# Performer's end: the first half's norm a batch sooner, the second half's blocks in front of the first half's down products

## The chip, the cores and the metric

The kernel runs on one core of one Trainium2 chip. The metric is the device time of one execution in microseconds. A profile is one execution recorded by the hardware profiler; times in it count from the start of the span.

## The reference

The program is a two-layer decoder on x of 8 batches, 128 tokens and 128 features, all in float32. The change touches the first sublayer alone, a Performer encoder with a feed-forward part. Its reference, cut to what matters:

```python
attn_out = jnp.einsum('bnhd,hdo->bno', num / den[..., None], Wo)
out1 = _layernorm(x + attn_out, ln1_g, ln1_b)      # norm 1
h = jax.nn.elu(out1 @ W1 + b1)                     # 128 -> 512 features
ffn_out = h @ W2 + b2                              # 512 -> 128, "down"
return _layernorm(out1 + ffn_out, ln2_g, ln2_b)    # norm 2
```

The result is added to the residual x. A cross attention over 16 heads follows it, then a mixture of experts and the second layer.

## The kernel before, in words

The work of each engine is written out by hand, in the order in which it is to run; engines wait for one another by semaphores. The stage `stage_performer` ends with a barrier of all engines, and `stage_cross0` starts behind it with a norm of the residual, with values from the context on TensorE (PE), and with a masked copy of the keys on GpSimd (POOL, L851).

The eight batches (tokens of one batch lie on the 128 partitions) go through a loop of `slot(n)`. In a slot PE projects batch n+1 (L491), transposes batch n-1's attention (L538), multiplies keys and values of n+1 (L511), transposes the query features of n (L520), multiplies the output matrix for n-1 (L546) and computes the numerators and denominators of n (L529, L531). VectorE (DVE) does `shift_q(n+1)` (L420 to L427), `take_kv(n+1)` (L432, L434), `divide(n)` (L443 to L448) and `add(n-1)` (L454), which adds the attention to `xhat`. ScalarE (ACT) squares, exponentiates and evicts.

The feed-forward part works on two halves of four batches, h = 0 and 1. The steps of one half:

- Norm 1 on DVE: `statistics` (L632, L636), then POOL's `rsqrt` of the variance (L610, L612), then `scale` (L647) and `shift` (L661). `LATE` is 6, so the statistics of the first half stand in slot 5 and its scale and shift in slot 6.
- PE `turn` transposes the half (L706), ACT `turned` evicts it to `xT` (L766).
- Four hidden blocks f = 0 to 3, 128 features each: PE `hidden` (L713) writes one PSUM bank; ACT `positive` is the relu (L771), DVE `negative` the minimum with 0 (L669), ACT `exp` (L776) its exponential, and DVE `gather` (L674) adds the two parts into `hT`, one quarter of the down products' input.
- PE opens the half's output bank with the `bias` (L725) and the residual by an identity product (`stream`, L719), and `down` (L733) adds four products for each f. The trace counts two passes for each product of this kind, so one f is eight passes.
- Norm 2 on DVE, from the output bank: `statistics`, POOL's `rsqrt`, `scale`, `shift` into the residual `xres`.

The keys of the next stage are computed here, too: two products on PE (L745) and two evictions on ACT (L785). ACT and DVE take their work strictly in the order written, and so a relu in front of an exponential, or statistics in front of a gather, hold back what is behind them.

The waits that the change turns on are of this form; `hmr` counts the negatives, `hTr` the gathers, `o1` the shifts of norm 1:

```python
def turn(pe, h, bank):
    pe.wait_ge(o1, h + 1)
def down(pe, h, first, end):
    for f in range(first, end):
        pe.wait_ge(hTr, PFB * h + f + 1)
```

Of the kernel before, what the change touches and what calls it, by code (L numbers as in the profile page):

```python
# [15 lines left out]
HB = NB // 2  # L16
# [17 lines left out]
PFB = PF // P  # L34
BANK, Y_BANK = ((3, 2, 3, 2), (1, 3, 2, 0)), (6, 7)
# [291 lines left out]
def performer_queries(nc, S, ctx, L):  # L327

    sem, psum, xres, xhat, xT, ident = S.sem, S.psum, S.xres, S.xhat, S.xT, S.ident
# [4 lines left out]
    def sb(name, shape, dt=F32):  # L334
# [9 lines left out]
    kvz, kfe, kfr, q_in, sqr, red, dq_in, qmx, qto, dqs, qex, qft, qfte, kv_in, kvr, num_in, rdn, nrm, att_in, atte, wo_in, xo = (  # L344
        sem(n) for n in (
            "b_zeros", "b_kf_exp", "b_kf", "b_q_psum", "b_sq", "b_diag", "b_dq_psum", "b_qmax", "b_qtot",
            "b_qe", "b_qf", "b_qfT_psum", "b_qfT", "b_kv_psum", "b_kv", "b_num_psum", "b_rden", "b_att",
            "b_attT_psum", "b_attT", "b_wo_psum", "b_x"))


    QF0, AT0, NR0, XO0 = 2, 3, 2, 1
    H0, LATE = HB - 1, NB - 2
    ffn_pool, ffn_act, ffn_dve, ffn_pe = performer_ffn(S, L)
# [62 lines left out]
    def queries_dve(dve):  # L416
        def shift_q(n, j):
            dd = psum[:, 2:4, :].rearrange("p a (h m) -> p (a h) m", m=PM)
            dve.wait_ge(sqr, n + 1)
            dve.tensor_reduce(diag[:, j], sq[:, j].rearrange("p (h d) -> p h d", h=PH), AX.X, ALU.add).then_inc(red, 1)  # L420
            dve.wait_ge(dq_in, n + 1)
            dve.tensor_reduce(qmax[:, j], dd, AX.X, ALU.max).then_inc(qmx, 1)
            dve.wait_ge(red, n + 1)
            dve.wait_ge(qmx, n + 1)
            dve.tensor_tensor(qtot[:, j], diag[:, j], qmax[:, j], ALU.add).then_inc(qto, 1)
            dve.wait_ge(qto, n + 1)
            dve.tensor_tensor(qe[:, j].rearrange("p (h m) -> p h m", h=PH), dd,  # L427
                              qtot[:, j, :, None].broadcast_to([P, PH, PM]), ALU.subtract).then_inc(dqs, 1)

        def take_kv(n, j):  # L430
            dve.wait_ge(kv_in, n + 1)
            dve.tensor_copy(kvb[:, j].rearrange("p (a q) n -> p a (q n)", a=2), psum[:, 4:6, 0:KQ * VA])  # L432
            for a in range(2):
                m = dve.tensor_copy(kvd[a * PM:(a + 1) * PM, j, a * VA:(a + 1) * VA],  # L434
                                    psum[a * PM:(a + 1) * PM, 5, (KQ - 1) * VA:KQ * VA])
            m.then_inc(kvr, 1)

        def divide(n, j):
            dve.wait_ge(num_in, (n + 1) * NUMS)
            two = psum[:, 4:6, 0:NQ7 * VA].rearrange("p a (q n) -> p a q n", n=VA)  # L440
            last_ = psum[:, 6, 0:2 * VA].rearrange("p (a n) -> p a n", n=VA)
            r2 = rden[:, j, 0:2 * NQ7].rearrange("p (a q) -> p a q", a=2)
            dve.reciprocal(r2, two[:, :, :, PD])  # L443
            dve.reciprocal(rden[:, j, 2 * NQ7:], last_[:, :, PD]).then_inc(rdn, 1)
            dve.wait_ge(rdn, n + 1)
            dve.tensor_tensor(att[:, j].rearrange("p (q a d) -> p a q d", a=2, d=PD)[:, :, 0:NQ7], two[:, :, :, 0:PD],
                              r2[:, :, :, None].broadcast_to([P, 2, NQ7, PD]), ALU.mult)
            dve.tensor_tensor(att[:, j, 2 * NQ7 * PD:].rearrange("p (a d) -> p a d", a=2), last_[:, :, 0:PD],  # L448
                              rden[:, j, 2 * NQ7:, None].broadcast_to([P, 2, PD]), ALU.mult).then_inc(nrm, 1)

        def add(n, bank=7):
            x = xhat[:, one(n), :].rearrange("p o d -> p (o d)")
            dve.wait_ge(wo_in, n + 1)
            dve.tensor_tensor(x, psum[:, bank, 0:D], x, ALU.add).then_inc(xo, 1)  # L454

        def slot(n, j):
            shift_q(n + 1, 1 - j)
            take_kv(n + 1, 1 - j)
            if n == LATE - 1:
                dve.wait_ge(xo, HB + XO0)  # L460
                ffn_dve.statistics(dve, 0, 0, xhat[:, 0:HB])
            if n == LATE:
                ffn_dve.scale(dve, 0, 0, xhat[:, 0:HB])
                ffn_dve.shift(dve, 0, 0)
            divide(n, j)
            if n:
                add(n - 1)

        dve.wait_ge(kvz, 1)
        shift_q(0, 0)  # L470
        take_kv(0, 0)
        for n in range(NB - 1):
            slot(n, n % 2)
        ffn_dve.negative(dve, 0, 0)
        divide(NB - 1, 1)
        ffn_dve.gather(dve, 0, 0)
        ffn_dve.negative(dve, 0, 1)
        add(NB - 2)
        ffn_dve.gather(dve, 0, 1)
        add(NB - 1, 6)  # L480
        dve.wait_ge(xo, NB + XO0)
        ffn_dve.finish(dve)
# [104 lines left out]
def performer_ffn(S, L):  # L587

    sem, psum, xres, xhat, xT, ident = S.sem, S.psum, S.xres, S.xhat, S.xT, S.ident
# [8 lines left out]
    st, mvr, eps_, rs, scaled, o1, tp, o1T, h_in, hrr, hmr, her, hTr, y_in, xb, xr = (  # L598
        sem(n) for n in (
            "f_stats", "f_mv", "f_var_eps", "f_rstd", "f_scaled", "f_out1", "f_tp", "f_out1T",  # L600
            "f_h_psum", "f_hr", "f_hm", "f_he", "f_hT", "f_y_psum", "f_x_b", "f_x"))

    def half(h):
        return slice(HB * h, HB * h + HB)
# [23 lines left out]
    class ffn_dve:  # L628
# [48 lines left out]
        @staticmethod  # L677
        def finish(dve):
            y0, y1 = (psum[:, bank].rearrange("p (b d) -> p b d", b=HB) for bank in Y_BANK)
            ffn_dve.statistics(dve, 1, 1, xhat[:, half(1)])  # L680
            ffn_dve.scale(dve, 1, 1, xhat[:, half(1)])
            ffn_dve.shift(dve, 1, 1)
            for f in range(2, PFB):
                ffn_dve.negative(dve, 0, f)
            for f in range(2, PFB):
                ffn_dve.gather(dve, 0, f)
            dve.wait_ge(y_in, 1)
            ffn_dve.statistics(dve, 2, 0, y0)
            ffn_dve.negative(dve, 1, 0)
            for f in range(1, PFB):  # L690
                ffn_dve.negative(dve, 1, f)
                ffn_dve.gather(dve, 1, f - 1)
            ffn_dve.gather(dve, 1, PFB - 1)
            ffn_dve.scale(dve, 2, 0, y0)
            dve.wait_ge(y_in, 2)
            ffn_dve.statistics(dve, 3, 1, y1)
            ffn_dve.scale(dve, 3, 1, y1)
            ffn_dve.shift(dve, 2, 0)
            ffn_dve.shift(dve, 3, 1)

    class ffn_pe:
# [36 lines left out]
        @staticmethod  # L738
        def finish(pe):
            for f in range(2, PFB):  # L740
                pe.wait_ge(hmr, f - 1)
                ffn_pe.hidden(pe, 0, f, BANK[0][f])
            pe.wait_ge(S.in_x0, 16 * 10)
            for h in range(2):
                pe.matmul(psum[:, 4 + h], S.x0w[:, 1], S.ctxT[:, h * HALF:(h + 1) * HALF], start=True, stop=True  # L745
                          ).then_inc(S.k_psum, 1)
            pe.wait_ge(L["in_row"], 80)
            ffn_pe.bias(pe, 0)
            ffn_pe.stream(pe, 0)
            ffn_pe.down(pe, 0, 0, 2)  # L750
            ffn_pe.bias(pe, 1)
            ffn_pe.turn(pe, 1, 0)
            ffn_pe.stream(pe, 1)
            ffn_pe.hidden(pe, 1, 0, BANK[1][0])
            for f in range(1, 3):
                pe.wait_ge(hmr, f + 2)
                ffn_pe.hidden(pe, 1, f, BANK[1][f])
            ffn_pe.down(pe, 0, 2, PFB)
            ffn_pe.hidden(pe, 1, 3, BANK[1][3])
            ffn_pe.down(pe, 1, 0, PFB)  # L760

    class ffn_act:
# [15 lines left out]
        @staticmethod  # L778
        def finish(act):
            for f in range(2, PFB):  # L780
                ffn_act.positive(act, 0, f)
            act.wait_ge(S.in_x0, 16 * 10)
            for h in range(2):
                act.wait_ge(S.k_psum, h + 1)
                act.activation(S.x0kT[:, h * HALF:(h + 1) * HALF], psum[:, 4 + h], ACT.Identity, bias=S.x0cols[:, 1:2]  # L785
                               ).then_inc(S.kT_made, 1)
            ffn_act.turned(act, 1, 0)
            for f in range(2, PFB):
                ffn_act.exp(act, 0, f)
            ffn_act.positive(act, 1, 0)  # L790
            for f in range(1, PFB):
                ffn_act.positive(act, 1, f)
                ffn_act.exp(act, 1, f - 1)
            ffn_act.exp(act, 1, PFB - 1)

    return ffn_pool, ffn_act, ffn_dve, ffn_pe
# [1308 lines left out]
```

## Time and profile before

| what | value |
|---|---|
| median of 3 runs | 707.49 us (707.3 to 708.85) |
| the profiled execution | 708.73 us |
| its span, first to last instruction | 706.9 us |
| mean granted clock of TensorE | 0.918 |
| PE busy | 601.1 us, 85% |
| DVE busy | 470.9 us, 67% |
| ACT busy | 327.3 us, 46% |

The profiled execution is 1.83 us longer than its span, since launch and end lie around it. The granted clock is a share of full speed: 1.00 is 2.4 GHz and 0.50 is 1.2 GHz. Busy shares are means over stages that differ, so the place of the change has to be read in the timeline of each engine.

### The profile page before, as it was taken

How to read it: one execution, taken by the hardware profiler on the slowest of the kernel's cores; microseconds unless marked ns; L12 is line 12 of the kernel's file. 1: busy time of each engine (PE TensorE's matmuls, PEld its weight loads, DVE VectorE, ACT ScalarE, POOL GpSimd, SP SyncE). 2: the span in 40 equal slices, each digit the busy share in tenths (PEclk: the TensorE clock that was granted, in tenths of full speed). 3: DMA queues.
4: the chain of work that ended last, by engine and by line, in shares of the span. 5: the costliest groups of instructions: out<-in, count | busy, mean ns of one | idle time of the engine just before them, and what ended most of it. 6: DMA issues, size and time to landing. Idle time of an engine off the chain costs nothing. (4 is left out here: it accounts for less than half of the span.)

```text
span 706.9 us, 9045 instructions
## 1 busy us (share of the span) xinstructions
PE 601.1 (85%) x3213; PEld 349.4 (49%) x3213; DVE 470.9 (67%) x1020; ACT 327.3 (46%) x515; POOL 95.9 (14%) x96
## 2 busy tenths in 40 slices
PE   4998899989598997899994869898998988987776
PEld 3343477766355554466664234343544434344435
DVE  2476465664748885444447587887979779782864
ACT  2333344544246552422220637576576666743640
POOL 1001222200165421000002000110101111001010
PEclk9999699999979999799997789999999999998655
DMA  9000000000030001301105000000000000000000
GB/s 307 7 0 0 1 1 2 1 2 0 1 90 2 1 2 28 137 17 30 30 0 149 28 0 1 0 1 1 0 1 0 1 0 1 0 0 1 1 0 31
DMA packets 11000, 15.50 MB, mean 22 GB/s; under 512 B 2768, under 2 KB 7760, under 8 KB 10704
## 3 DMA queue, kind: packets, MB, share of 16 engines
q1 hardware_dynamic: 10960, 14.97, 6.7%
q8 instruction: 24, 0.39, 0.2%
q14 instruction: 16, 0.13, 0.1%
HBM read 14.44 MB, written 0.52 MB: 21 GB/s over the span
## 5 line engine op out<-in xcount | busy, mean ns | idle before, releaser
L1590 PE MATMUL psum<-l_xnT,l_wqkv 128*128 128x512 f32 x96 | 52.8, 663 | 7.2 <-ACT l_q L1483 6.2
L1406 DVE TENSOR_TENSOR l_r<-l_r,l_t 128x1024 f32<-128x1024 f32 x48 | 57.1, 1218 | 0.1
L1313 POOL TENSOR_TENSOR rstd<-rstd,nhalf 128x4 f32<-128x4 f32 x16 | 25.0, 1563 | 229.1 <-DVE rstd L1350 229.1
L1406 DVE TENSOR_TENSOR l_t<-l_q 128x1024 f32<-128x1024 f32 (+1 forms) x32 | 55.4, 1751 | 0.4 <-ACT l_q L1483 0.4
L1483 ACT ACTIVATE l_q<-psum,l_cols 128x512 f32<-128x512 f32 x48 | 32.0, 682 | 43.7 <-PE psum L1590 43.7
L1078 ACT ACTIVATE m_sg<-psum 128x512 f32<-128x512 f32 x32 | 19.0, 597 | 59.4 <-PE psum L1176 59.4
L1112 DVE TENSOR_TENSOR m_fT<-m_sg,psum 128x512 f32<-128x512 f32 x32 | 21.9, 687 | 32.8 <-ACT m_sg L1078 32.8
L1355 DVE TENSOR_SCALAR xhat<-l_x,mv,rstd 128x128 f32<-128x128 f32 x64 | 17.8, 341 | 28.4 <-ACT l_x L1508 27.0
L1175 PE MATMUL psum<-xT,m_wg 128*128 128x512 f32 x64 | 34.7, 626 | 1.5 <-DVE m_fT L1112 1.5
L1590 PEld LDWEIGHTS psum<-l_xnT,l_wqkv 128*128 128x128 f32 x96 | 18.7, 208 | 32.5 <-issue 18.9
L1184 PEld LDWEIGHTS psum<-m_wd,m_fT 128*128 128x128 f32 x256 | 30.8, 192 | 6.7 <-issue 6.7
L862 DVE TENSOR_REDUCE x_max<-psum 128x4 f32<-128x512 f32 x32 | 21.9, 685 | 18.0 <-PE psum L969 18.0
L1176 PE MATMUL psum<-xT,m_wu 128*128 128x512 f32 x64 | 33.6, 607 | 0.0
L851 POOL TENSOR_TENSOR x_km<-x0kT,headmask 128x2048 f32<-128x2048 f32 x8 | 29.7, 3714 | 28.4 <-PE psum L969 26.9
L922 ACT ACTIVATE x_e<-x_e 128x512 f32<-128x512 f32 x32 | 20.2, 630 | 28.8 <-DVE x_e L864 28.8
L969 PE MATMUL psum<-x_km,x_qT 128*128 128x512 f32 x64 | 32.3, 594 | 0.9 <-issue 0.9
L1639 PEld LDWEIGHTS psum<-l_wm,l_g 128*128 128x128 f32 x256 | 29.8, 192 | 3.8 <-issue 3.8
L1184 PE MATMUL psum<-m_wd,m_fT 128*128 (+1 forms) x256 | 30.8, 275 | 0.0
L1630 PE MATMUL psum<-l_xnT,l_wf 128*128 128x512 f32 x64 | 30.1, 614 | 0.7
L1639 PE MATMUL psum<-l_wm,l_g 128*128 128x128 f32 x256 | 29.9, 275 | 0.0
L1514 ACT ACTIVATE l_g<-psum,l_cols 128x512 f32<-128x512 f32 x32 | 22.0, 687 | 15.7 <-PE psum L1630 15.7
L1595 PE MATMUL psum<-l_q,l_minus_turn 128*128 128x512 f32 x48 | 25.6, 616 | 2.2 <-ACT l_q L1493 2.1
(263 smaller groups left out, 1276.7 us busy)
## 6 DMA issues: line engine op xcount, KB each, us to landing
l_wqkv<-in_lwqkv_dram SPq DMA_DIRECT2D x4, 384.0 KB, 5.2
m_wg<-in_mwg_dram SPq DMA_DIRECT2D x8, 128.0 KB, 2.3
m_wu<-in_mwu_dram SPq DMA_DIRECT2D x8, 128.0 KB, 2.4
m_wd<-in_mwd_dram SPq DMA_DIRECT2D x1, 1024.0 KB, 7.0
l_wf<-in_lwf_dram SPq DMA_DIRECT2D x4, 256.0 KB, 5.5
l_wm<-in_lwm_dram SPq DMA_DIRECT2D x1, 1024.0 KB, 7.5
xres<-in_x_dram SPq DMA_DIRECT2D x1, 512.0 KB, 3.8
p_wkT<-in_pwkT_dram SPq DMA_DIRECT2D x1, 512.0 KB, 4.2
```

The source lines that it names most:

```text
L851: pool.tensor_tensor(km[:, n % 2], kT[:, None, n * P:(n + 1) * P].broadcast_to([P, XH, P]), S.headmask[:, :, None].broadcast_to([P, XH, P] ...
L969: pe.matmul(psum[:, k], qT[:, n * P:(n + 1) * P], km[:, j, k * XHC:(k + 1) * XHC].rearrange("p h n -> p (h n)"), start=True, stop=True).th ...
L1175: pe.matmul(psum[:, h], wg[:, j, fb * P:(fb + 1) * P], xT[:, h * HALF:(h + 1) * HALF], start=True, stop=True)
L1176: pe.matmul(psum[:, 2 + h], wu[:, j, fb * P:(fb + 1) * P], xT[:, h * HALF:(h + 1) * HALF], start=True, stop=True).then_inc(gu, 1)
L1184: m = pe.matmul(psum[:, 4 + 2 * j + h, q * P:(q + 1) * P], fT[:, j, 2 * fb + h, q * P:(q + 1) * P], wd[:, one(e * MFB + fb), :].rearrange( ...
L1313: pool.tensor_tensor(S.rstd[:, h], S.rstd[:, h], S.nhalf[:, 0:HB], ALU.pow).then_inc(N.rstd, 1)
L1406: dve.tensor_tensor(out, x, y, op).then_inc(ham, 1)
L1483: act.activation(Q[:, h, 2 * (c_ % 2), KQV[c_ // 2]], psum[:, Q_BANK[n]], ACT.Identity, bias=cols[:, l, LQB + c_:LQB + c_ + 1]).then_inc(q ...
L1590: pe.matmul(psum[:, Q_BANK[n]], wqkv[:, l, ORDER[n]], xnT[:, h], start=True, stop=True).then_inc(q_in, 1)
L1595: pe.matmul(psum[:, Q_BANK[X_AT[n]]], turn_[:], Q[:, u % 2, 3, KQV[n]], start=False, stop=True, skip_group_check=True).then_inc(red, 1)
L1630: pe.matmul(psum[:, 4 + f % 3], wf[:, l, f * P:(f + 1) * P], xnT[:, h], start=True, stop=True).then_inc(h_in, 1)
L1639: m = pe.matmul(psum[:, 7, k * P:(k + 1) * P], gT[:, h, f, k * P:(k + 1) * P], wm[:, l * LFB + f], start=False, stop=(f == LFB - 1 and k = ...
```

## The change

The first half's statistics move to the head of slot 5, in front of batch 6's `shift_q`, and its scale and shift from slot 6 to slot 5, behind batch 6's `take_kv`. In the tail PE takes bias, transposes, residual and the first two hidden blocks of the second half in front of the first half's bias, residual and down products; the hidden blocks 2 and 3 stand between the first half's two pairs of down groups. ACT and DVE are reordered to match. Nothing is added or removed.

```diff
         def slot(n, j):
+            if n == LATE - 1:
+                dve.wait_ge(xo, HB + XO0)
+                ffn_dve.statistics(dve, 0, 0, xhat[:, 0:HB])
             shift_q(n + 1, 1 - j)
             take_kv(n + 1, 1 - j)
             if n == LATE - 1:
-                dve.wait_ge(xo, HB + XO0)
-                ffn_dve.statistics(dve, 0, 0, xhat[:, 0:HB])
-            if n == LATE:
                 ffn_dve.scale(dve, 0, 0, xhat[:, 0:HB])
                 ffn_dve.shift(dve, 0, 0)
             divide(n, j)
...
             ffn_dve.statistics(dve, 1, 1, xhat[:, half(1)])
             ffn_dve.scale(dve, 1, 1, xhat[:, half(1)])
+            ffn_dve.negative(dve, 0, 2)
             ffn_dve.shift(dve, 1, 1)
-            for f in range(2, PFB):
-                ffn_dve.negative(dve, 0, f)
-            for f in range(2, PFB):
-                ffn_dve.gather(dve, 0, f)
+            ffn_dve.negative(dve, 0, 3)
+            ffn_dve.gather(dve, 0, 2)
+            ffn_dve.negative(dve, 1, 0)
+            ffn_dve.gather(dve, 0, 3)
+            ffn_dve.negative(dve, 1, 1)
+            ffn_dve.gather(dve, 1, 0)
+            ffn_dve.negative(dve, 1, 2)
+            ffn_dve.gather(dve, 1, 1)
+            ffn_dve.negative(dve, 1, 3)
             dve.wait_ge(y_in, 1)
             ffn_dve.statistics(dve, 2, 0, y0)
-            ffn_dve.negative(dve, 1, 0)
-            for f in range(1, PFB):
-                ffn_dve.negative(dve, 1, f)
-                ffn_dve.gather(dve, 1, f - 1)
-            ffn_dve.gather(dve, 1, PFB - 1)
+            ffn_dve.gather(dve, 1, 2)
+            ffn_dve.gather(dve, 1, 3)
             ffn_dve.scale(dve, 2, 0, y0)
...
             pe.wait_ge(L["in_row"], 80)
+            ffn_pe.bias(pe, 1)
+            ffn_pe.turn(pe, 1, 0)
+            ffn_pe.stream(pe, 1)
+            for f in range(2):
+                if f:
+                    pe.wait_ge(hmr, f + 2)
+                ffn_pe.hidden(pe, 1, f, BANK[1][f])
             ffn_pe.bias(pe, 0)
             ffn_pe.stream(pe, 0)
             ffn_pe.down(pe, 0, 0, 2)
-            ffn_pe.bias(pe, 1)
-            ffn_pe.turn(pe, 1, 0)
-            ffn_pe.stream(pe, 1)
-            ffn_pe.hidden(pe, 1, 0, BANK[1][0])
-            for f in range(1, 3):
-                pe.wait_ge(hmr, f + 2)
-                ffn_pe.hidden(pe, 1, f, BANK[1][f])
+            pe.wait_ge(hmr, 4)
+            ffn_pe.hidden(pe, 1, 2, BANK[1][2])
+            ffn_pe.hidden(pe, 1, 3, BANK[1][3])
             ffn_pe.down(pe, 0, 2, PFB)
-            ffn_pe.hidden(pe, 1, 3, BANK[1][3])
             ffn_pe.down(pe, 1, 0, PFB)
...
             for f in range(2, PFB):
                 ffn_act.positive(act, 0, f)
+            ffn_act.exp(act, 0, 2)
...
             ffn_act.turned(act, 1, 0)
-            for f in range(2, PFB):
-                ffn_act.exp(act, 0, f)
-            ffn_act.positive(act, 1, 0)
-            for f in range(1, PFB):
+            ffn_act.exp(act, 0, 3)
+            for f in range(PFB):
                 ffn_act.positive(act, 1, f)
-                ffn_act.exp(act, 1, f - 1)
+                if f:
+                    ffn_act.exp(act, 1, f - 1)
             ffn_act.exp(act, 1, PFB - 1)
```

On DVE, in slot 5, the order was this (L420 to L434 is batch 6's `shift_q` and `take_kv`, L443 begins batch 5's `divide`):

```order
L420 TENSOR_REDUCE p_diag<-p_sq 128x16
L422 TENSOR_REDUCE p_qmax<-psum 128x16
L425 TENSOR_TENSOR p_qtot<-p_diag,p_qmax 128x16
L427 TENSOR_TENSOR p_qe<-psum,p_qtot 128x1024
L432 COPY p_kvb<-psum 128x520
L434 COPY p_kv_last<-psum 64x65 x2
L632 BN_STATS stats<-xhat 128x6 x4
L636 BN_AGGR mv<-stats 128x2 x4
L443 RECIPROCAL p_rden<-psum 128x14
```

And now it is this, at the same place:

```order
L632 BN_STATS stats<-xhat 128x6 x4
L636 BN_AGGR mv<-stats 128x2 x4
L420 TENSOR_REDUCE p_diag<-p_sq 128x16
L422 TENSOR_REDUCE p_qmax<-psum 128x16
L425 TENSOR_TENSOR p_qtot<-p_diag,p_qmax 128x16
L427 TENSOR_TENSOR p_qe<-psum,p_qtot 128x1024
L432 COPY p_kvb<-psum 128x520
L434 COPY p_kv_last<-psum 64x65 x2
L647 SCALAR_TENSOR_TENSOR xhat<-xhat,mv,p_rows 128x128 x4
L661 SCALAR_TENSOR_TENSOR xhat<-xhat,rstd,p_rows 128x128 x4
L443 RECIPROCAL p_rden<-psum 128x14
```

The statistics moved ahead of batch 6's six operations, and scale and shift (L647, L661) came in from the next slot.

On PE, from the key products (L745) to the stage's end, the order was this (L725 bias, L719 stream, L733 down, L706 transposes, L713 hidden block; `p_vaug` holds `hT`):

```order
L745 MATMUL psum<-ctxT,x0w 128x512 x2
L725 MATMUL psum<-p_rows,ones 128x512
L719 MATMUL psum<-xhat,ident 128x512
L733 MATMUL psum<-p_w,p_vaug 128x128 x8
L725 MATMUL psum<-p_rows,ones 128x512
L706 MATMUL psum<-ident,xhat 128x128 x4
L719 MATMUL psum<-xhat,ident 128x512
L713 MATMUL psum<-xT,p_w 128x512 x3
L733 MATMUL psum<-p_w,p_vaug 128x128 x8
L713 MATMUL psum<-xT,p_w 128x512
L733 MATMUL psum<-p_w,p_vaug 128x128 x16
```

And now, with the changed kernel's line numbers (three higher here: L748 keys, L728 bias, L722 stream, L736 down, L709 transposes, L716 hidden block):

```order
L748 MATMUL psum<-ctxT,x0w 128x512 x2
L728 MATMUL psum<-p_rows,ones 128x512
L709 MATMUL psum<-ident,xhat 128x128 x4
L722 MATMUL psum<-xhat,ident 128x512
L716 MATMUL psum<-xT,p_w 128x512 x2
L728 MATMUL psum<-p_rows,ones 128x512
L722 MATMUL psum<-xhat,ident 128x512
L736 MATMUL psum<-p_w,p_vaug 128x128 x8
L716 MATMUL psum<-xT,p_w 128x512 x2
L736 MATMUL psum<-p_w,p_vaug 128x128 x24
```

The transposes and two hidden blocks of the second half moved ahead of the first half's bias, stream and first down products; the last hidden block moved ahead of the first half's last down products, so that 24 products of L736 stand in a row.

On DVE, from the second half's shift of norm 1 (L661) on, the order was this (L669 `negative`, L674 `gather`, L632 and L636 the first half's statistics for norm 2):

```order
L661 SCALAR_TENSOR_TENSOR xhat<-xhat,rstd,p_rows 128x128 x4
L669 TENSOR_SCALAR p_vaug<-psum,p_b 128x512 x2
L674 SCALAR_TENSOR_TENSOR p_vaug<-p_ddk 128x512 x2
L632 BN_STATS stats<-psum 128x6 x4
L636 BN_AGGR mv<-stats 128x2 x4
L669 TENSOR_SCALAR p_vaug<-psum,p_b 128x512 x2
L674 SCALAR_TENSOR_TENSOR p_vaug<-p_ddk 128x512
L669 TENSOR_SCALAR p_vaug<-psum,p_b 128x512
```

And now, from the second half's scale on:

```order
L669 TENSOR_SCALAR p_vaug<-psum,p_b 128x512
L661 SCALAR_TENSOR_TENSOR xhat<-xhat,rstd,p_rows 128x128 x4
L669 TENSOR_SCALAR p_vaug<-psum,p_b 128x512
L674 SCALAR_TENSOR_TENSOR p_vaug<-p_ddk 128x512
L669 TENSOR_SCALAR p_vaug<-psum,p_b 128x512
L674 SCALAR_TENSOR_TENSOR p_vaug<-p_ddk 128x512
L669 TENSOR_SCALAR p_vaug<-psum,p_b 128x512
L674 SCALAR_TENSOR_TENSOR p_vaug<-p_ddk 128x512
L669 TENSOR_SCALAR p_vaug<-psum,p_b 128x512
L674 SCALAR_TENSOR_TENSOR p_vaug<-p_ddk 128x512
L669 TENSOR_SCALAR p_vaug<-psum,p_b 128x512
L632 BN_STATS stats<-psum 128x6 x4
```

All four negatives of the second half and its first two gathers now stand in front of the first half's statistics, and only its gathers 2 and 3 behind them.

## Rows read from the trace of the kernel before

**Rows 1.** The page, part 1: busy time, share of the span, instructions.

```profile
PE 601.1 (85%) x3213; PEld 349.4 (49%) x3213; DVE 470.9 (67%) x1020; ACT 327.3 (46%) x515; POOL 95.9 (14%) x96
```

**Rows 2.** Timeline of PE: start, duration, engine, line, operation [idle before <- what ended it].

```profile
137.82 1.78 PE L529 MATMUL psum<-p_kvb,p_qfT 64*128 64x65 f32 x28
...
146.44 1.95 PE L546 MATMUL psum<-p_wo,p_attT 128*128 128x128 f32 x16
150.25 0.63 PE L706 MATMUL psum<-ident,xhat 128*128 128x128 f32 x4 [1.87 <-DVE xhat L661]
```

**Rows 3.** Timeline of DVE, slots 5 and 6 of the loop.

```profile
132.34 1.22 DVE L420 TENSOR_REDUCE p_diag<-p_sq 128x16 f32<-128x1024 f32 x1 [0.98 <-ACT p_sq L373]
...
136.75 0.45 DVE L434 COPY p_kv_last<-psum 64x65 f32<-64x65 f32 x2
137.23 0.87 DVE L632 BATCH_NORM_STATS2 stats<-xhat 128x6 f32<-128x128 f32 x4
138.14 0.38 DVE L636 BATCH_NORM_AGGREGATE mv<-stats 128x2 f32<-128x6 f32 x4
140.12 0.25 DVE L443 RECIPROCAL p_rden<-psum 128x14 f32<-128x14 f32 x1 [1.61 <-PE psum L531]
...
145.50 1.22 DVE L427 TENSOR_TENSOR p_qe<-psum,p_qtot 128x1024 f32<-128x1024 f32 x1
...
147.72 1.14 DVE L647 SCALAR_TENSOR_TENSOR xhat<-xhat,mv,p_rows 128x128 f32<-128x128 f32 x4
148.97 1.14 DVE L661 SCALAR_TENSOR_TENSOR xhat<-xhat,rstd,p_rows 128x128 f32<-128x128 f32 x4
```

**Rows 4.** Timeline of POOL: the root for the first half's norm 1.

```profile
138.88 1.02 POOL L612 TENSOR_TENSOR rstd<-rstd,nhalf 128x4 f32<-128x4 f32 x1
```

**Rows 5.** Timeline of PE, the tail of the stage.

```profile
167.76 1.12 PE L725 MATMUL psum<-p_rows,ones 1*128 1x512 f32 x2
...
172.70 0.66 PE L706 MATMUL psum<-ident,xhat 128*128 128x128 f32 x4
...
174.13 2.81 PE L713 MATMUL psum<-xT,p_w 128*128 128x512 f32 x6
176.78 1.95 PE L733 MATMUL psum<-p_w,p_vaug 128*128 128x128 f32 x16
178.57 1.02 PE L713 MATMUL psum<-xT,p_w 128*128 128x512 f32 x2
182.30 4.57 PE L733 MATMUL psum<-p_w,p_vaug 128*128 128x128 f32 x32 [2.71 <-DVE p_vaug L674]
```

**Rows 6.** Timeline of ACT, the tail.

```profile
173.39 0.60 ACT L766 ACTIVATE xT<-psum 128x512 f32<-128x512 f32 x1 [4.84 <-PE psum L706]
...
180.90 0.63 ACT L776 ACTIVATE p_ddk<-p_vaug 128x512 f32<-128x512 f32 x1 [4.08 <-DVE p_vaug L669]
```

**Rows 7.** Timeline of DVE, the tail.

```profile
168.09 1.40 DVE L669 TENSOR_SCALAR p_vaug<-psum,p_b 128x512 f32<-128x512 f32 x2
...
178.77 0.89 DVE L632 BATCH_NORM_STATS2 stats<-psum 128x6 f32<-128x128 f32 x4 [2.94 <-PE psum L733]
...
186.91 0.89 DVE L632 BATCH_NORM_STATS2 stats<-psum 128x6 f32<-128x128 f32 x4 [0.31 <-PE psum L733]
```

**Rows 8.** Windows: length, busy time of each engine, PEclk, DMA share, GB/s.

```profile
179.50:182.30 2.80, 0.09 (x1) 0.00 (x0) 2.69 (x9) 1.41 (x3) 1.20 (x2) 1.00 0.00 0
...
186.90:192.60 5.70, 0.00 (x0) 0.00 (x0) 4.50 (x20) 0.00 (x0) 1.20 (x2) 0.87 0.00 0
192.60:198.60 6.00, 5.92 (x12) 2.77 (x12) 5.25 (x25) 5.34 (x5) 3.15 (x7) 0.50 0.62 148
198.60:204.80 6.20, 6.20 (x20) 4.45 (x20) 0.60 (x1) 1.79 (x3) 6.20 (x2) 0.50 0.27 114
```

**Rows 9.** Timelines of POOL and PE, the next stage's masked keys and first product.

```profile
198.22 4.45 POOL L851 TENSOR_TENSOR x_km<-x0kT,headmask 128x2048 f32<-128x2048 f32 x1 [1.49 <-POOLq L846]
...
207.29 3.67 PE L969 MATMUL psum<-x_km,x_qT 128*128 128x512 f32 x8 [0.94 <-issue]
```

## The prediction

> **What bounds the kernel now.** I read the page first. PE is busy for 85% of the span [rows 1], but that share is a mean over stages, and the page's chain of waits covers only the program's last microseconds, far from this change. So I went to the timeline of each engine, between 126 and 208 us, which is the Performer's query loop from batch 4 on, its FFN, and the first microseconds of the stage behind it.
>
> In the loop PE is the engine without gaps; one batch takes about 10.5 us. The one gap near its end is 1.87 us before the transposes of the first half at 150.25, and the row names its cause: DVE's shift of norm 1 [rows 2]. That shift ran from 148.97 to 150.11, right behind the scale at 147.72, and the scale stood behind batch 7's copies [rows 3]. POOL had the root ready from 139.90 on [rows 4], 9 us before the shift ran. The place in DVE's queue made PE wait, nothing else.
>
> In the tail PE runs without a gap from 167.76 to 179.59, then waits 2.71 us for DVE, then takes 4.57 us for 32 passes [rows 5]. 16 passes of the same kind take from 176.78 to 178.57, 0.9 us for eight, so 32 need 3.6 us: PE was also being fed too slowly while it worked. Behind that PE has nothing left: DVE takes the statistics of the second half at 186.91 as soon as PE is done [rows 7], the last norm follows on DVE, and PE is idle until the next stage at 192.6 [rows 8]. So PE's end at 186.87 sets the stage's end, and the stage's end sets everything later.
>
> **Part 1, the norm of the first half a batch sooner.** DVE now takes the statistics ahead of batch 6's shift_q, and scale and shift behind batch 6's copies; PE's order doesn't change up to the second half's blocks.
> - Statistics: 137.23 to 138.52, so 1.3 us [rows 3]. They start at 131.36, where DVE otherwise waits 0.98 us for ACT. So 0.35 us of them stick out, and all of batch 6's shift_q and copies come 0.35 us later. Its copies ended at 137.20 and now end at 137.55; PE's numerators, which wait for them, started at 137.82 [rows 2]. It fits with 0.2 us to spare, so I cost it at nothing. If that cover were gone, PE would lose what is over, at most 0.35 us.
> - Scale and shift: 147.72 to 150.11, so 2.4 us [rows 3]. From 137.56 they end at 139.96; batch 5's divide waited for PE until 140.12 anyway, 1.61 us of idle time. It fits with 0.15 us to spare. Cost: nothing, at most 0.2 us.
> - POOL's root takes 1.02 us behind a 0.2 us addition [rows 4]. With the statistics at 132.7 it is ready at 134, long before the shift at 138.8. It no longer stands in front of batch 7's addition.
> - Gain: PE's transposes now wait for nothing of the norm. What is late next is PE itself: its output products of 146.44 last to 148.39 [rows 2]. The bank that the transposes write is freed by batch 7's subtraction, 145.50 plus 1.22 [rows 3], 1.6 us earlier. So they start at 148.3 in place of 150.25. All that follows on PE, ACT and DVE hangs on them in turn, and DVE has 2.4 us less in front of it. **1.9 us saved.** Bounds: 1.3 if both covers fail, 2.0.
>
> **Part 2, the tail's order.** I count in the times of before and take part 1 off at the end. The work of PE between 167.76 and 179.5 is the same set of instructions in another order, so its end stays, if no gap opens in it.
> - The second half's transposes now stand behind one bias at 168.8. DVE's shift for that half ended where the two negatives follow it, at 168.1 [rows 7]; with one negative (0.7 us) ahead of it, filling the wait for POOL, it ends 0.25 us later, at 168.4. ACT evicts the transposes 0.69 us after they start (172.70, 173.39) [rows 5, 6], so at 169.5 to 170.1, behind its two key evictions, which an exponential of 0.6 us now precedes and which end near 169.2. PE's stream of 0.95 us fills that time. No gap.
> - The hidden blocks 0 and 1 end at 172.0, 3.0 us earlier than in the order of before. The blocks 2 and 3, two of 0.9 us, and the two last down groups of the first half, 1.8 us, still stand in front of 179.5: block 2 starts at 175.9.
> - ACT and DVE take 0.6 to 0.7 us for each 128x512 operation [rows 6, 7]. Block 2 reaches ACT at 177.0 (1.14 us after its start), its relu ends at 177.7, and exp 1 stands behind that relu on ACT: 178.3. Gather 1 ends at 179.1 on DVE, negative 3 at 179.8. So the down groups 0 and 1 of the second half have their input before PE reaches them at 179.5 and 180.4. **The 2.71 us of idle time go.**
> - What is late next: DVE has the first half's statistics (1.3 us, from 179.8, when the last down product lands) in front of gathers 2 and 3. Those end at 181.8 and 182.4. PE wants group 2 at 181.3 and waits 0.5 us, and it ends with group 3 at 183.8. Before: 186.87.
> - Behind PE the same DVE tail runs as before, and DVE has finished the first half's scale by 183.5. The stage ends as much sooner as PE does. **3.0 us saved.** Bounds: nothing, if the order of ACT and DVE opens gaps as large as the one that is closed; 3.8, if PE runs all four groups at 0.9 us.
>
> **The clock.** PE's granted clock is 1.00 in the tail, its 2.7 us gap included. It falls during the 5.7 us without a matmul, and it is 0.50 from 192.6 to 204.8 with PE busy for nearly all of it [rows 8]. That gap is as long in the changed kernel. The gap which closes therefore buys no clock, and I add nothing. The Trainium skill, TensorE: Matmul & The Clock Gate, section on the clock gate, says that inactivity throttles the array, and that the point of the change isn't tied to the kernel's own work but moves from run to run. By that rule the sum holds on average, with an edge that can land elsewhere against the work, all of which has moved by 4.9 us. From rows: if the rise near 204.8 comes 2 us sooner or later against the work, PE at half clock gains or loses 1 us. I take 0, and plus or minus 1 us for the range.
>
> **The sum.** 1.9 + 3.0 = 4.9 us. The profiled execution took 708.73 us, so it would take 703.8; the median of the runs is 707.49, 1.24 below, which gives 702.6. A measurement of this kernel can tell about 0.2%, 1.4 us, from no change.
>
> **The rivals.**
> - The clock stays up over the stage's start, 698.0. Then PE is done early, and the first product of the next stage waits for POOL's masked keys, 198.22 plus 4.45, so 202.7 in place of 207.29 [rows 9]: 4.6 us more. For it: a gap of 2.7 us leaves the clock up. Against it: nothing shortens the 5.7 us gap. 7%. The skill's rule on the moving point is what leaves it open.
> - Part 2 gives half, 704.1: the relu in front of exp 1 and the statistics in front of gathers 2 and 3 open new gaps on PE, 1.5 us in all. For it: I count only 0.4 to 1.3 us between gather 1 and its reader. 12%.
> - Part 1 gives nothing, 704.5: a wait takes the place of the one removed, for instance the numerators of batch 6 behind ACT's or DVE's work. Against it: all that they wait for is over by 147.8. 8%.
> - It doesn't show, 707: clock edges in later stages, where many stretches are at half clock, land worse by 4 us in total. 5%.
> - **Slower**, 709.4: the clock falls inside the tail, in which the moved transposes, biases and short products stand closer together. A stretch at 0.50 as long as the one measured, 13.6 us, over PE's gapless work costs half of its length, 6.8 us. It decides from about 10 us on; a shorter one only eats the gain. Against it: the tail of before held 1.00 with a longer gap than any that I expect now. 3%.
>
> **How the numbers follow.** My forecast, 702.6, holds 65%, with its own range of 701.4 to 703.9. The range of 8 in 10 takes in the two partial cases and the clock's plus or minus 1 us on the ungated bound: 700.6 to 705.0. It leaves out the clock that stays up, the case that doesn't show, and the slower one. Faster by over 0.2%: 65 + 7 + 12 + 8 = 92%. Within: 5%. Slower: 3%.
>
> **What would show it.** In the profile after: the first half's transposes start within 0.2 us of the end of PE's output products, and batch 5's divide doesn't start later than 10.6 us after batch 4's; from the key products on PE has no gap over 0.6 us; the last four down groups take 4.1 to 4.5 us; the stage starts at 187.8; PE's clock is at half for about 12 us behind that. I am wrong if PE waits in front of the second half's down products for over 1 us, if the numerators of batch 5 wait for DVE, or if the stage starts earlier by 4.9 us and the total doesn't follow; then the clock's stretches have moved.

## The result, and the profile after

The changed kernel takes 699.5 us (median of 6 runs, 696.7 to 702.01) against 707.51 us before (6 runs, 706.5 to 708.85). The ratio is 0.9887, with a 95% interval of 0.986 to 0.9915. That is 8.0 us less, with 6.0 to 9.9 us in the interval. The forecast was 4.9 us less, 702.6, in a range of 700.6 to 705.0. The direction was right and the size was not. The profiled execution took 699.4 us, with a span of 697.6 us.

PE's timeline after, in the loop and in the tail. The lines that answer to [rows 2] and [rows 5] have numbers three higher, as in the order shown above:

```profile
135.60 1.78 PE L529 MATMUL psum<-p_kvb,p_qfT 64*128 64x65 f32 x28
...
144.28 1.95 PE L546 MATMUL psum<-p_wo,p_attT 128*128 128x128 f32 x16
146.07 0.60 PE L709 MATMUL psum<-ident,xhat 128*128 128x128 f32 x4
...
163.55 1.12 PE L728 MATMUL psum<-p_rows,ones 1*128 1x512 f32 x2
...
171.72 1.88 PE L716 MATMUL psum<-xT,p_w 128*128 128x512 f32 x4
173.44 3.73 PE L736 MATMUL psum<-p_w,p_vaug 128*128 128x128 f32 x32
177.51 2.05 PE L736 MATMUL psum<-p_w,p_vaug 128*128 128x128 f32 x16 [0.34 <-DVE p_vaug L674]
185.38 2.04 PE L951 MATMUL psum<-x0rows,ones 1*128 1x512 f32 x2 [5.81 <-PEq L2026]
```

Two gaps are gone. The first half's transposes (L709) follow the output products (L546) with no idle time, where [rows 2] had 1.87 us of it. In the tail one gap of 0.34 us is left, in front of the last two down groups, where [rows 5] had 2.71 us and then four slow groups. Read as distances: from batch 5's numerators (L529) to the transposes it is 10.47 us, and was 12.43. From the transposes to the next stage's first product it is 39.31 us, and was 42.43 (150.25 to 192.68). The two parts saved 1.96 and 3.12 us, 5.1 us in all.

But the first line is already 2.2 us earlier than in [rows 2], before anything that the change touches. And behind the stage more time is missing. To see where, I cut both traces at the first product of each stage. These are the windows before, from batch 5's numerators to the next stage, then the next stage up to its first key product, the rest of that stage, the mixture of experts, the second layer, its cross attention, and the router with the output. The first value is the length, the third from the end the granted clock.

```profile
137.80:192.70 54.90, 43.32 (x320) 30.96 (x319) 34.30 (x102) 20.86 (x30) 6.91 (x10) 0.99 0.00 1
192.70:207.30 14.60, 13.66 (x35) 7.60 (x35) 5.83 (x25) 8.47 (x10) 10.73 (x8) 0.59 0.37 109
207.30:285.70 78.40, 69.84 (x734) 40.72 (x734) 58.37 (x112) 37.10 (x66) 24.05 (x10) 0.98 0.06 19
285.70:384.00 98.30, 89.17 (x400) 56.30 (x400) 49.54 (x146) 23.31 (x37) 2.73 (x14) 0.94 0.14 43
384.00:651.00 267.00, 226.73 (x753) 113.55 (x753) 210.24 (x387) 162.92 (x239) 25.01 (x16) 0.95 0.02 7
651.00:691.60 40.60, 30.97 (x190) 17.44 (x191) 30.06 (x101) 20.68 (x81) 4.80 (x8) 0.62 0.00 1
691.60:706.90 15.30, 9.20 (x48) 9.12 (x48) 6.57 (x24) 0.26 (x1) 0.00 (x0) 0.54 0.10 36
```

And these are the same windows after:

```profile
135.60:185.40 49.80, 42.66 (x320) 30.71 (x319) 34.68 (x96) 20.82 (x30) 6.56 (x8) 0.96 0.00 1
185.40:199.40 14.00, 12.86 (x34) 6.95 (x34) 5.83 (x25) 8.36 (x10) 10.73 (x8) 0.64 0.35 114
199.40:277.90 78.50, 69.60 (x735) 40.93 (x735) 58.39 (x112) 37.13 (x66) 24.07 (x10) 0.98 0.07 19
277.90:374.50 96.60, 87.50 (x400) 55.16 (x400) 49.55 (x146) 23.33 (x37) 2.74 (x14) 0.96 0.14 44
374.50:641.60 267.10, 226.97 (x752) 113.42 (x752) 210.26 (x386) 163.12 (x239) 25.03 (x16) 0.95 0.03 7
...
682.30:697.60 15.30, 9.16 (x48) 9.09 (x48) 6.56 (x24) 0.26 (x1) 0.00 (x0) 0.54 0.10 36
```

Two stages behind the change are shorter although their code is the same: the next stage's start by 0.5 us (clock 0.64 in place of 0.59) and the mixture of experts by 1.7 us (0.96 in place of 0.94). DVE, ACT and POOL are busy for the same time in both. Only PE's time differs, and so the clock is the first suspect. The span's 9.3 us are 5.1 of the two parts, 2.2 ahead of them, and 2.0 behind them.

One thing in the loop was not expected. The first half's shift, four operations of 128x128, takes 2.78 us where it took 1.14 in [rows 3]. This is DVE's timeline after:

```profile
134.90 0.45 DVE L434 COPY p_kv_last<-psum 64x65 f32<-64x65 f32 x2
135.38 1.14 DVE L647 SCALAR_TENSOR_TENSOR xhat<-xhat,mv,p_rows 128x128 f32<-128x128 f32 x4
136.63 2.78 DVE L661 SCALAR_TENSOR_TENSOR xhat<-xhat,rstd,p_rows 128x128 f32<-128x128 f32 x4
139.43 0.25 DVE L443 RECIPROCAL p_rden<-psum 128x14 f32<-128x14 f32 x1
...
175.43 0.89 DVE L632 BATCH_NORM_STATS2 stats<-psum 128x6 f32<-128x128 f32 x4
176.35 0.38 DVE L636 BATCH_NORM_AGGREGATE mv<-stats 128x2 f32<-128x6 f32 x4
176.77 1.29 DVE L674 SCALAR_TENSOR_TENSOR p_vaug<-p_ddk 128x512 f32<-128x512 f32 x2
```

POOL adds its constant to batch 7's keys during most of it:

```profile
137.09 1.90 POOL L359 TENSOR_TENSOR p_kf<-p_kf,p_epsk 128x1024 f32<-128x1024 f32 x1 [5.25 <-ACT p_kf L368]
```

The view of the shift's line gives the shortest, the median and the longest duration in ns, here of both halves' shifts of norm 1:

```profile
L661 DVE SCALAR_TENSOR_TENSOR xhat<-xhat,rstd,p_rows x8: 339/348/1981, 136.6 to 163.7; 128x128 f32<-128x128 f32 x8
```

So it is not four slower operations. One alone takes 1.98 us: in the trace it is the third of the first half's four, which starts at 137.16, 0.07 us behind POOL's addition, and ends at 139.14, just behind that addition's end at 138.99.

In the tail the statistics of the first half stand in front of the last two gathers, as worked out, and the one gap that PE has left waits for exactly these gathers.

### The profile page after: what moved, and what is told of

Its sections match the earlier page's. It is cut to its first block and busy times, and to the rows that moved or that the text cites. A ratio compares the mean times of both kernels' runs of the same rounds, so it can differ in the third digit from the quotient of the medians.

```text
span 697.6 us, 9045 instructions
## 1 busy us (share of the span) xinstructions
PE 595.8 (85%) x3213; PEld 346.5 (50%) x3213; DVE 472.2 (68%) x1020; ACT 327.5 (47%) x515; POOL 96.8 (14%) x96
```

## The experiments

The experiments fall into three sets, each on one chip with its own runs of the kernel before, so each time stands against the before of its set. Every kernel has several times, but one trace.

**Part 1 alone** is the loop edit without the tail, which is the first piece of the change's diff:

```diff
         def slot(n, j):
+            if n == LATE - 1:
+                dve.wait_ge(xo, HB + XO0)
+                ffn_dve.statistics(dve, 0, 0, xhat[:, 0:HB])
             shift_q(n + 1, 1 - j)
...
             if n == LATE - 1:
-                dve.wait_ge(xo, HB + XO0)
-                ffn_dve.statistics(dve, 0, 0, xhat[:, 0:HB])
-            if n == LATE:
                 ffn_dve.scale(dve, 0, 0, xhat[:, 0:HB])
```

> The loop edit alone; the tail as before. Theory A (the change saves 5.0 us by its own steps, 1.9 of them here, and the 3 us beyond come from where the clock's edges happen to land): 1.9 us faster, about 705.6, with runs scattered by plus or minus 1.5; the first half's transposes follow PE's output products without a gap, and the tail's 2.7 us gap is still there. Theory B (the 3 us beyond come with the change in every run, since stretches at half clock behind it are shortened by the shift in time): 1.9 plus a share of the 3 us, so 3 or more. Theory C (part 1 is where the step was mis-sized): 4 to 5 us in the distance from batch 5's numerators to the transposes.

Measured: 701.9 us against 706.75, ratio 0.9928 (0.9906 to 0.995), so about 5 us. The distance to the transposes is 10.47 us, so the step itself gave its 1.96 and theory C is out. The tail even lost 0.95 us, because the clock fell right behind the 2.71 us gap that is still there: it is 1.00 up to 181.4, which is 0.7 us into the next products, and 0.50 for the 3.4 us that follow. The four down groups behind that gap show it, at 5.55 us in place of 4.57 [rows 5]:

```profile
177.00 1.02 PE L713 MATMUL psum<-xT,p_w 128*128 128x512 f32 x2
180.73 5.55 PE L733 MATMUL psum<-p_w,p_vaug 128*128 128x128 f32 x32 [2.71 <-DVE p_vaug L674]
```

```profile
174.50:181.40 6.90, 4.19 (x27) 2.88 (x26) 4.09 (x13) 2.77 (x5) 1.20 (x2) 1.00 0.01 2
181.40:184.80 3.40, 3.40 (x18) 3.31 (x17) 3.30 (x8) 1.37 (x3) 0.00 (x0) 0.50 0.00 0
```

So what the edit saves up to the next stage is 1.0 us here (1.96 less 0.95), and some 4 us more came from behind it. That speaks for theory B.

**Part 2 alone** is the tail's order without the loop edit, here as a difference to the changed kernel:

```diff
         def slot(n, j):
-            if n == LATE - 1:
-                dve.wait_ge(xo, HB + XO0)
-                ffn_dve.statistics(dve, 0, 0, xhat[:, 0:HB])
             shift_q(n + 1, 1 - j)
             take_kv(n + 1, 1 - j)
             if n == LATE - 1:
+                dve.wait_ge(xo, HB + XO0)
+                ffn_dve.statistics(dve, 0, 0, xhat[:, 0:HB])
+            if n == LATE:
                 ffn_dve.scale(dve, 0, 0, xhat[:, 0:HB])
```

> The tail's order alone; the loop as before. Theory A: 3.1 us faster, about 704.4; the transposes' 1.87 us gap is still there, the distance from those transposes to the next stage's first product is 39.3 us in place of 42.4. Theory B: 3.1 plus a share of the 3 us. DVE's shift of the first half's norm takes 1.14 us again, not 2.78, if POOL's addition beside it was what stretched it.

Measured: 703.9 us against 706.75, ratio 0.9958 (0.9943 to 0.9974): 3.0 us, just the 3.1 of the tail (39.33 us from the transposes to the next stage), and nothing beyond. DVE's shift took its 1.14 us here, with POOL's addition at another time.

**The changed kernel again**, without any edit:

> The changed kernel once more. Theory A: its runs scatter around 702.5, so the median comes out 5 us under before, plus or minus 1.5, and the profile differs from the first one in the stretches at half clock ahead of the change. Theory B: 8 us under before again, as in the first six runs (699.5).

Measured: 697.8 us against 706.75, ratio 0.987 (0.9848 to 0.9892). That is 9.2 us less, with 7.6 to 10.7 in the interval, where theory A had 5. The extra isn't chance. Theory A is out for the changed kernel. The trace is of the slowest of these five runs, 700.49 us; the others took 696.7 to 698.8.

**Fillers on PE at the stage's end:**

```diff
             ffn_pe.down(pe, 1, 0, PFB)
+            keep_warm(pe, S, 1, 6)
```

> The changed kernel with six products of 128x512 on PE behind the last down product, into a bank that nobody needs, so that PE isn't idle for 5.8 us ahead of the next stage. If idleness is what makes the clock fall there, it stays at 1.00 over the stage's start, the first key product waits for POOL's masked keys, and the time falls by 4 to 4.6 us against the changed kernel, to about 695.5. If the clock falls anyway (in the next stage's own one-row products and transposes), the gain is 0 to 2 us. Slower only if the fillers hold up the stage's barrier.

Measured: 699.9 us against 706.75, ratio 0.9906 (0.9886 to 0.9926), no gain over the changed kernel, where 695.5 was expected. Both halves of that are in its windows:

```profile
185.70:196.50 10.80, 9.64 (x34) 5.42 (x35) 5.83 (x25) 8.36 (x10) 8.00 (x8) 0.84 0.49 147
196.50:275.00 78.50, 68.47 (x734) 40.20 (x734) 58.36 (x112) 37.12 (x66) 26.81 (x11) 0.99 0.07 19
275.00:374.50 99.50, 90.31 (x401) 57.38 (x401) 49.62 (x147) 23.32 (x37) 2.74 (x14) 0.93 0.14 43
```

The next stage reaches its first key product in 10.8 us in place of 14.0, and the clock there is 0.84: it still falls, but later and for 3.4 us only. But the mixture of experts then takes 99.5 us in place of 96.6, at a clock of 0.93. So 3.2 us were won, about 2.8 of them given back by edges that now fall elsewhere, and 0.5 us lost because the stage starts later behind the fillers (39.82 us from the transposes in place of 39.31). This was my fast rival (the clock stays up over the stage's start); made to happen, it isn't worth its 4.6 us.

**A pure delay**, to tell a shift in time from the edits. In each of four kernels n idle products go in between batch 6's numerators and batch 7's transposes, with n = 2 (1.7 us) or n = 4 (3.4 us):

```diff
         for n in range(NB - 1):
             slot(n, n % 2)
+        for _ in range(2):
+            pe.matmul(psum[:, 3], ident[:], xT[:, HALF:2 * HALF], start=True, stop=True)
         turn_q(NB - 1, 1, NB, NB - 2)
```

On the kernel before:

> The kernel before with a pure delay: two idle products of 128x512 on PE (0.86 us each) between batch 6's numerators and batch 7's transposes. Theory A (plain addition; the 3 us beyond the steps were chance): 1.7 us slower than before, 708.5. Theory B (a shift in time changes where the clock's edges fall on the stages behind; with shifts of 0 and 3.1 us no extra was seen, with 2.0 and 5.1 us 3 us extra, so it comes and goes as the shift grows): not additive, between 705.3 and 708.5; a median under 707.5 speaks for B.

Measured: 706.23 us against 708.03, ratio 0.9976 (0.9961 to 0.9991). Two useless products make the kernel faster.

On the changed kernel, two:

> The changed kernel with the same delay of 1.7 us. What lies behind is then 3.4 us earlier than before, nearly as with the tail's edit alone (3.1). Theory A: 1.7 us over the changed kernel, 700.3. Theory B: the extra of 3 us is lost, 703.5. Theory C (part 1's edit brings the extra by something that it does on an engine, not by time): 700.3 as well, since the edit is in.

Measured: 704.15 us against 708.03, ratio 0.9945 (0.9921 to 0.9968). It lies 3.9 us under before (2.3 to 5.6), where its place in time is 3.4 us earlier. Theory A's loss of 1.7 us would have left 6.3. The extra is lost.

On the changed kernel, four:

> The changed kernel with four such products, 3.4 us. What lies behind is 1.7 us earlier than before, nearly as with part 1 alone (2.0). Theory A and C: 3.4 us over the changed kernel, 702.0. Theory B: 702 too, because the extra comes back, so that this kernel is faster than the one with half the delay.

Measured: 704.7 us against 708.03, ratio 0.9946 (0.9926 to 0.9966). With twice the delay it is as fast as with half. I had expected 702 by every theory, and by B a time under that with half the delay; neither came. What did come is part of the extra: it lies 3.8 us under before (2.4 to 5.2), where its place in time is 1.7 us earlier.

On part 1 alone, two:

> Part 1 alone with the delay of 1.7 us, so that what lies behind stands where it stood before, 0.2 us earlier. Theory A: 1.7 us over part 1 alone, 703.7. Theory B: the extra is lost, 706.6, like before. Theory C: 703.7.

Measured: 707.34 us against 708.03, ratio 0.9996 (0.9983 to 1.0009). Brought back to within 0.3 us of its old place in time, the kernel with part 1 is as slow as before. Theory C, by which the edit itself brings the extra on some engine, had 703.7. The edit brings no extra; its shift does.

**The shift of norm 1 away from POOL's addition:**

```diff
                 ffn_dve.scale(dve, 0, 0, xhat[:, 0:HB])
-                ffn_dve.shift(dve, 0, 0)
             divide(n, j)
+            if n == LATE - 1:
+                ffn_dve.shift(dve, 0, 0)
```

> The changed kernel with the first half's shift behind batch 5's divide instead of in front of it, so that it no longer runs beside POOL's addition of batch 7. If the two engines get in each other's way when they run together, the shift takes 1.14 us again in place of 2.78, and batch 5's divide starts about 1.5 us sooner. If the stretch has another cause (the data, the instruction), it stays at 2.78. Either way the distance from batch 5's numerators to the transposes should stay at 10.47 us, since PE set it, and the time that of the changed kernel.

Measured: 699.8 us against 707.3, ratio 0.99 (0.9868 to 0.9933), like the changed kernel. Its DVE timeline has the short shift and batch 5's divide waiting for PE again:

```profile
137.07 1.14 DVE L648 SCALAR_TENSOR_TENSOR xhat<-xhat,mv,p_rows 128x128 f32<-128x128 f32 x4
139.53 0.24 DVE L443 RECIPROCAL p_rden<-psum 128x14 f32<-128x14 f32 x1 [1.31 <-PE psum L532]
...
141.03 1.13 DVE L662 SCALAR_TENSOR_TENSOR xhat<-xhat,rstd,p_rows 128x128 f32<-128x128 f32 x4
```

From the numerators' start the divide comes after 2.2 us in place of 3.8, and the transposes after 10.40 in place of 10.47. So the longer shift is due to the two engines running together, and PE didn't care.

**Fillers in the second layer's stage**, and in both places:

```diff
             def _(pe):
+                keep_warm(pe, S, 1, 6)
                 pe.wait_ge(in_c, 64)
```

> The changed kernel with six products of 128x512 on PE at the start of the second layer's stage, where PE was idle for 7.6 us and the clock at half for 13.7 us. If the filler holds the clock, 2 to 5 us less than the changed kernel, 693 to 696; if the landing of later edges takes it back, as behind the Performer's fillers, no gain.

> The fillers of both places. If gains at two places add up: 3.2 at the first stage start, less 2.8 given back in the mixture of experts as measured with the Performer's fillers alone, plus what the other fillers give: 693 to 696. If what was given back there depends on the landing alone, the result can be better or worse by 3 us than the sum.

Measured: 698.0 us (ratio 0.9877, 0.9851 to 0.9904) and 699.5 us (0.9877, 0.9838 to 0.9916) against 707.3. Neither is told apart from the changed kernel, and neither reached the 693 to 696 that was hoped for. In the trace of the first the clock falls 6.8 us later around the second layer's start than in the kernel with the late shift (191.3 and 184.5 us behind the first stage's start), and from that layer's first product to its cross attention it is still 268.4 us against 268.3. No kernel tried beats the changed one.

## Why the prediction was wrong, and where it was right

**What the time behind the stage hangs on.** For each trace this is the time from the next stage's first product to the end of the span. The kernels with fillers are left out; in all the others the code there is the same. Beside it stand how much earlier than before that stage starts, counted from batch 5's numerators (which stand ahead of every edit), and how long behind the stage's start the clock rises again.

| kernel | stage earlier by, us | clock rises behind its start, us | from its start to the end, us |
|---|---|---|---|
| before | 0 | 12.1 | 514.3 |
| part 1, delay of 1.7 | 0.3 | 12.1 | 514.3 |
| part 2 alone | 3.1 | 11.9 | 514.1 |
| changed, delay of 1.7 | 3.4 | 12.0 | 514.2 |
| changed | 5.1 | 10.2 | 512.2 |
| changed, again | 5.1 | 10.5 | 512.4 |
| changed, delay of 3.4 | 1.7 | 10.4 | 512.4 |
| changed, shift late | 5.2 | 10.4 | 510.4 |
| part 1 alone | 1.0 | 9.8 | 509.8 |
| before, delay of 1.7 | -2.6 | 9.7 | 509.6 |

The rows fall into groups that agree within 0.2 us whatever the edit, and the group goes with where the clock's edge stands against the stage's start, with one exception. Between the ends lie 4.7 us. On the kernel before, the delay of 1.7 us moved the stage by 2.6, because the clock now fell right behind the tail's gap as it did with part 1 alone; the 4.7 us outweigh that. The exception is the 510.4, which parts from the 512.4 in the last stage alone (13.4 in place of 15.2 us). Why the last edges fell otherwise there is open.

**Why it comes back from run to run.** Each execution's clock stands otherwise against the start of the program, and batch 5's numerators lie anywhere between 135.3 and 138.2 us in the traces. That scatter is the 2.2 us ahead of the change in the first profile, and it isn't the change's. But from the last rise ahead of the query loop to batch 5's numerators it is 48.9 to 49.3 us in all thirteen traces. These are the windows of the changed kernel, at half clock before 86.3 us and at full clock up to the numerators:

```profile
82.90:86.30 3.40, 3.40 (x13) 2.00 (x12) 1.56 (x4) 0.00 (x0) 1.67 (x1) 0.50 0.00 0
86.30:135.60 49.30, 48.69 (x479) 37.17 (x477) 32.05 (x64) 24.33 (x24) 11.25 (x8) 1.00 0.01 1
```

So the loop stands at a fixed distance from the clock's edges, and a shift of what lies behind it can move the later stages against them in the same way in run after run. What ties it I only argue, from these windows: PE is busy for all of the stretch at half clock ahead of the loop (3.40 of 3.40 us), so that its work there ends the sooner, the sooner the clock rises.

It isn't so in all runs. With 54.9 us from the numerators to the stage, 514.3 us behind its start and the numerators at 135.3 to 138.2 us, the kernel before would take 706.2 to 709.2 us; 6 of its 56 times lie under that, down to 703.77. For the changed kernel the same sum gives 699.1 to 702.1 us, and 5 of its 11 times lie under that, down to 696.66. Unless their numerators stood earlier than in any trace, the later stages were shorter still in those. They have no trace, so by which edges stays open.

**Point by point.**
- Part 1: forecast 1.9 us, measured 1.96. The two covers were counted with 0.2 and 0.15 us to spare. The first held. The second didn't: the shift took 2.78 us, and batch 5's divide started 12.1 us behind batch 4's (127.34 to 139.43), where my sign for it was 10.6 at most. PE lost nothing, since it needs that divide only behind 3.5 us of projections (137.63 to 141.08). The cost of nothing was right, but by another and larger cover than the one named, so that part was luck.
- Part 2: forecast 3.0 us, measured 3.12. The 2.71 us gap went. The wait for the gathers behind the statistics was forecast at 0.5 us and is 0.34.
- The clock: this step failed. I wrote "I take 0, and plus or minus 1 us", on the argument that the edges land at random against the work. The runs showed 2.0 us in the profile after, 1.9 and 3.9 in the traces of the changed kernel again and with its shift late, and the delays showed that it belongs to the shift. 5.1 plus 2 to 4 is 7 to 9 us, and 8.0 and 9.2 were measured (ratios 0.9887 and 0.987). I had also bounded it by one edge near 204.8 alone, while the clock is at half in ten stretches from there to the end, in the traces before and after, and each can move. Even that first one was off: the clock rose 10.2 us behind the stage's start, where I had about 12.
- The rule that I leaned on, in the Trainium skill, TensorE: Matmul & The Clock Gate, section on the clock gate, is that the point of the change isn't tied to the kernel's work. The traces agree as to the program's start and differ as to the loop, where 48.9 to 49.3 us was measured each time. The measurement decides.
- The rivals: the clock that stays up didn't happen by itself. "The clock falls inside the tail" didn't happen in the changed kernel, but did with part 1 alone, at 0.95 us, right behind the very gap that part 2 closes. "It doesn't show, since edges land worse by 4 us" had the right mechanism, with a size up to the one measured (2 to 4 us), and I gave it no chance with the other sign.

## What to carry to other kernels

Where PE changes between two clocks, a saving of a few microseconds isn't worth its own length: here a delay of 1.7 us made the program 1.7 us faster, and an edit worth 2 us showed 5, or nothing once its shift in time was undone. Before an effect is put down to an edit, compare distances between landmarks inside the trace (they agreed with the forecast within 0.15 us), and undo the shift with a pure delay. A range for a small change has to hold what the later stages' clock can do, which can be read from two or three kernels that differ by a delay alone.

## What the runs showed of the hardware

DVE's four operations of 128x128 with a per-partition scalar took 2.78 us in place of 1.14 while POOL ran a 128x1024 addition of 1.90 us beside them, and all of the difference was in the one that started right behind POOL's: 1.98 us, against 0.34 to 0.35 for the others. With the two apart the four took 1.13 us. POOL's own addition kept its time, 1.89 to 1.90 us, in both. In the tail the reverse is seen in the changed kernel's first trace, and in its second: POOL's two small operations for the root started 0.05 and 0.21 us behind the start of one of DVE's gathers each and took 0.69 and 1.33 us, against 0.19 and 1.02 us in the loop before [rows 4]. The gathers kept their 0.68 to 0.69 us. No run took that pair apart. Keeping PE busy over a stage boundary kept the clock higher there (0.84 in place of 0.64 over the next stage's start), and the total didn't follow.

Whether the clock fell behind an idle stretch depended on more than its length. The tail's gap of 2.71 us left it at 1.00 in the kernel before and in part 1 with the delay, and was followed, 0.5 to 0.7 us behind its end, by 3.4 us at 0.50 in part 1 alone and in the kernel before with the delay.
